# Making a pair's normalised rows on ScalarE and GpSimd instead of VectorE in the attention loop of a fused transformer block

## The chip, the cores and the metric

The kernel runs as one launch on one core of a Trainium2 chip. The metric is the device time of the launch in microseconds, the median of three runs. A core has five engines that run their own instruction queues in order and meet at semaphores: TensorE (PE in the rows, PEld its weight load), VectorE (DVE), ScalarE (ACT), GpSimd (POOL) and SyncE (SP, which only starts transfers here).

## The reference

The reference embeds 16 images of 16 patches each and joins them with 128 text tokens per image, so a batch element has 144 rows of 192 numbers. Then comes attention with 12 heads, and a mixture of 8 experts of which each row takes 2. What the change touches is the second normalisation and what feeds the router.

```python
def _layernorm(x, axis=-1, eps=1e-05):
    m = jnp.mean(x, axis=axis, keepdims=True)
    v = jnp.var(x, axis=axis, keepdims=True)
    return (x - m) / jnp.sqrt(v + eps)
...
    h = jnp.concatenate([h, txt], axis=1)
    h = h + _L0_attn_ref(_layernorm(h, axis=-1), L0_attn_w_attn, L0_attn_b_attn, L0_attn_w_proj, L0_attn_b_proj)
    h = h + _L0_ffn_ref(_layernorm(h, axis=-1), L0_ffn_router_w, L0_ffn_w1, L0_ffn_w2)
```

The router computes `logits = x @ router_w.T`, a softmax and the top two; each chosen expert computes `gelu(toks @ w1e) @ w2e`, and the results are added back with their weights.

## The kernel before

**Stages.** The image tokens and the first normalisation come first (to about 60 us of the profiled execution), then the attention (to about 232 us), then the experts, in slots of 256 or 128 routed rows. The attention runs in eight steps (`STEPS`) of two batch elements each: step 0 by itself, steps 1 to 6 as a loop whose body holds two steps, and step 7 by itself (`attention`, line 358). Every engine has its own function `step` with the order of its work written out by hand; nothing is reordered by a planner.

**A step.** A step k handles batch element n = 2k+1 in its first half and n = 2k+2 in its second. For each there are: scores and image scores on TensorE (lines 570, 580); row maxima of them on VectorE (`maxima`, `image_maxima`); the negated maxima through TensorE (`minus_max`, line 591) and ScalarE (`aux`, line 973); the transposed scores (line 600); exponentials on ScalarE (`exps`, lines 982 and 984); the value products (`values`, line 621); and, one half later, the weighted sums in three parts (`weighted`, lines 639 and 641). VectorE divides these in four parts (`normalise`): a stream transpose (line 1274), a reciprocal (1276), a second transpose (1278) and the division (1283), which lets the next value products begin, since they write the same bank. `out_project` (line 653) and `residual` (line 1290) add the attention's result to the rows h1. In between, the projections of the next two elements are computed in six chunks (`chunk`, line 567), each of which ScalarE (`half`, lines 965 and 968) and VectorE (`low`, lines 1240 and 1242) split into a high and a low f16 part.

**The post path.** In step k the finished pair i = k-1 is prepared for the experts. `post_stats` (lines 1295 to 1301) makes mean and variance on VectorE; GpSimd takes the power -0.5 (`powers`, line 1671). `post_rows` makes the normalised rows on VectorE: part 0 the rows in f32 (line 1310), part 1 their f16 high halves (line 1316), part 2 the low halves (lines 1317 and 1318). Then `post_t` transposes them on TensorE (lines 662 to 664), `post_x2` copies them out on ScalarE (line 1001), `post_router` multiplies them by the router (line 671), and `route` on VectorE picks experts and places; `post_pos` (line 1369 on) needs ScalarE's `post_exp` and TensorE's `post_rank`. GpSimd copies the rows (`rows_twice`, lines 1752 and 1753) and scatters them to memory (`scatter`, line 1759, counted by `row_st`). The next `chunk(k+2, 2)` on TensorE waits for `dv_place`, which line 1369 counts.

**Weights.** During the attention the experts' weights are loaded by SyncE (`weights`), split into f16 halves by ScalarE (`split_high`, line 1012) and GpSimd (`split_low`, line 1768); a buffer is loaded again once GpSimd has read it.

**Waits.** `wait_alone` is a wait for the constants and then the one named. A `Link` counts VectorE's or GpSimd's own instructions where one needs the one before; `link.per` is their number in a loop body.

## Time and profile before

| | |
|---|---|
| median of 3 runs | 414.3 us (414.21 to 414.99) |
| the profiled execution | 414.41 us, its span 412.4 us |
| TensorE busy | 348.3 us (84%) |
| VectorE busy | 268.1 us (65%) |
| ScalarE busy | 202.3 us (49%) |
| GpSimd busy | 218.1 us (53%) |

The span is the time from the first to the last recorded instruction; the profiled execution's own time is what the runs are compared by. A busy share is a mean over stages that differ, so the argument goes by the rows of the attention alone.

The table of 40 slices of the page shows where TensorE was busy (each digit tenths of a slice of 10.3 us) and which clock it was granted:

```profile
PE   0896579798888888888888789979999999999980
DVE  3989545738898989888888795935445454545430
PEclk9999668969999999999999999999999999999995
```

The attention is about slices 6 to 22; TensorE's clock there is at its higher level but for the end of step 0.

### The profile page before, as it was taken

The numbers are of one execution on the slowest core, as the hardware profiler recorded it, in microseconds if no ns is written. First come the engines' busy times: TensorE is split into PE (matmuls) and PEld (weight loads), VectorE is DVE, ScalarE is ACT, GpSimd is POOL, SyncE is SP. The second block draws the span as 40 slices with busy tenths as digits, with TensorE's granted clock in tenths as the row PEclk, the third lists the DMA queues.
The fourth block names the chain that finished last, engine by engine and source line by source line (L and its number), as shares of the span: only waits on it lengthen the run. The fifth ranks groups of instructions, "written<-read, shape, count | busy, mean of one in ns | idle before, by whom it ended". The sixth has DMA issues, their size and how long they took to land. (4 is left out here: it accounts for less than half of the span.)

```text
span 412.4 us, 13450 instructions
## 1 busy us (share of the span) xinstructions
PE 348.3 (84%) x4716; PEld 281.2 (68%) x4716; DVE 268.1 (65%) x841; ACT 202.3 (49%) x438; POOL 218.1 (53%) x286
## 2 busy tenths in 40 slices
PE   0896579798888888888888789979999999999980
PEld 0795346465655565665666579769999999999860
DVE  3989545738898989888888795935445454545430
ACT  4435225655655565656562376643635445464320
POOL 4764203633465656656574277754655556545632
PEclk9999668969999999999999999999999999999995
DMA  8974101450414141414101313344544454334221
GB/s 239 256 179 108 64 2 27 115 150 3 135 62 137 58 134 58 134 58 134 58 0 60 101 49 120 137 99 69 75 73 67 63 79 70 53 48 49 31 30 19
DMA packets 29327, 35.07 MB, mean 85 GB/s; under 512 B 3602, under 2 KB 25539, under 8 KB 29283
## 3 DMA queue, kind: packets, MB, share of 16 engines
q1 hardware_dynamic: 20931, 26.32, 22.5%
q0 software_dynamic: 8352, 8.14, 13.3%
q8 instruction: 30, 0.49, 0.5%
q14 instruction: 14, 0.11, 0.1%
HBM read 22.54 MB, written 11.91 MB: 84 GB/s over the span
## 5 line engine op out<-in xcount | busy, mean ns | idle before, releaser
L821 PE MATMUL bank<-area,w1s 128*128 128x256 f16 (+1 forms) x750 | 83.5, 265 | 2.1 <-ACT area L1097 1.4
L1090 ACT ACTIVATE area<-bank 128x512 f16<-128x512 f32 (+1 forms) x75 | 42.3, 564 | 70.5 <-PE bank L821 67.0
L821 PEld LDWEIGHTS bank<-area,w1s 128*128 x750 | 69.0, 98 | 11.6 <-issue 2.7
L836 PE MATMUL bank<-w2s,area 128*128 x828 | 73.1, 246 | 0.7 <-DVE xt L1523 0.6
L836 PEld LDWEIGHTS bank<-w2s,area 128*128 128x128 f16 x828 | 66.4, 98 | 3.5 <-issue 1.0
L1505 DVE TENSOR_TENSOR area<-area 128x512 f16<-128x512 f32 (+1 forms) x75 | 46.2, 643 | 29.7 <-ACT area L1091 29.6
L1759 POOL DMA_INDIRECT routed_rows<-area x36 | 37.0, 1026 | 41.7 <-DVE area L1380 31.6
L1829 POOL DMA_INDIRECT out<-xt,area x25 | 40.3, 1613 | 33.8 <-DMA out<-xt,area 20.8
L1829 POOL DMA_INDIRECT out<-xt x21 | 34.0, 1619 | 30.3 <-DMA out<-xt 20.7
L567 PE MATMUL bank<-xt,wqk 128*128 (+1 forms) x255 | 42.7, 305 | 0.8 <-DVE xt L1227 0.8
L1091 ACT ACTIVATE area<-bank 128x512 f32<-128x512 f32 (+1 forms) x75 | 42.0, 560 | 0.0
L982 ACT ACTIVATE area<-bank 128x432 f32<-128x432 f32 x64 | 30.5, 538 | 19.5 <-PE bank L608 19.5
L1252 DVE TENSOR_REDUCE area<-bank 128x3 f16<-128x432 f32 x64 | 35.8, 602 | 4.9 <-PE bank L577 4.9
L1744 POOL COPY area<-xt 128x128 f16 (+1 forms) x48 | 13.7, 324 | 41.0 <-PE bank L629 36.9
L567 PEld LDWEIGHTS bank<-xt,wqk 128*128 128x128 f16 x255 | 23.1, 103 | 11.0 <-issue 2.0
L1768 POOL TENSOR_TENSOR w1s<-stage,w1s 128x768 f32 (+1 forms) x16 | 26.0, 1644 | 5.1 <-ACT w1s L1012 5.1
L653 PE MATMUL bank<-wp,area 128*128 128x192 f32 x108 | 21.9, 341 | 6.7 <-DVE area L1240 5.8
L1240 DVE SCALAR_TENSOR_TENSOR area<-bank,bq,area 128x288 f16<-128x288 f32 x26 | 13.3, 512 | 21.1 <-ACT area L965 21.1
L639 PE MATMUL bank<-area 128*128 128x144 f32 x96 | 23.7, 329 | 1.2 <-DVE area L1265 1.2
L1671 POOL TENSOR_TENSOR rs<-ve,nhalf 128x2 f32<-128x2 f32 (+1 forms) x13 | 11.5, 887 | 24.5 <-DVE ve L1301 9.7
L653 PEld LDWEIGHTS bank<-wp,area 128*128 128x128 f32 x108 | 17.5, 194 | 7.7 <-DVE area L1240 6.5
L965 ACT ACTIVATE area<-bank,bqlo,cst 128x288 f16<-128x288 f32 x26 | 15.7, 607 | 13.5 <-PE bank L567 13.5
(249 smaller groups left out, 653.9 us busy)
## 6 DMA issues: line engine op xcount, KB each, us to landing
stage<-a_w SPq DMA_DIRECT2D x16, 384.0 KB, 3.3
stage<-a_w SPq DMA_DIRECT2D x16, 192.0 KB, 3.2
area<-routed_rows SPq DMA_DIRECT2D x12, 196.0 KB, 2.5
w2s<-a_tok_w SPq DMA_DIRECT2D x3, 720.0 KB, 13.3
routed_rows<-area SPq DMA_DIRECT2D x9, 196.0 KB
xt<-routed_rows SPq DMA_DIRECT2D x9, 196.0 KB, 3.1
h<-a_txt SPq DMA_DIRECT2D x2, 768.0 KB, 14.5
area<-a_w SPq DMA_DIRECT2D x8, 192.0 KB, 3.3
```

The costliest lines, as they stand in the source:

```text
L567: last = mm(bank[first_bank(i, c)][:, 0:2 * S], wqk[:, k, c, :], xt[:, t, cols], start=n == 0, stop=n == 4)
L653: last = mm(bank[u][:, 0:D], src(j), wp[:, j, :], start=j == 0, stop=j == HJ - 1)
L821: last = mm(o, w, xe[q][:, t, 0:rows], start=n == 0, stop=n == 4)
L836: last = mm(bank[7][:, D * h:D * h + D], g[q][:, at:at + P], w, start=f == 0 and k == 0 and g is gh, stop=f == FC - 1 and k == 1)
L982: last = actf(pt[u].rearrange("p (j c) t -> p j c t", c=4)[:, :, c, :], by_j(2 + c), ACT.Exp, scale=DH ** -0.5)
L1090: actf(chunks_of(gh[q], b, rows), src, ACT.Gelu_apprx_tanh)
L1091: actf(chunks_of(g32[b], 0, rows), src, ACT.Gelu_apprx_tanh).then_inc(ac_g, 1)
L1252: last = v.tensor_reduce(mmax[u][:, c, 0:HJ], by_j(2 + c), AX, ALU.max)
L1505: v.tensor_tensor(chunks_of(gl[q], b, rows), chunks_of(g32[b], 0, rows), chunks_of(gh[q], b, rows), ALU.subtract).then_inc(dv_gl, 1)
L1759: g.indirect_dma_start(routed[:, :], bass.IndirectOffsetOnAxis(ap=at[:, u, k:k + 1], axis=0), rows[:, u, k, :], None).then_inc(row_st, 16)
L1768: g.tensor_tensor(lo, staged[n], hi, ALU.subtract).then_inc(po_split, 1)
L1829: g.indirect_dma_start(out[:, :], bass.IndirectOffsetOnAxis(ap=xr[s % 8][:, h, ROW_ID:ROW_ID + 1].bitcast(U32), axis=0), yb[s % 4][:, h, : ...
```

## The change

- VectorE's `post_stats` moves behind the last part of `normalise`, in steps 1 to 6 it doesn't stand between its parts any more, and `low(k+1, ., 4)` moves behind it too. It also writes the mean times -1 (`mneg`).
- GpSimd multiplies `mneg` by the power -0.5 (`nb`), behind a wait for its own power, before it counts `po_rs`.
- In steps 1 to 6 VectorE makes no rows. ScalarE makes them (`rows_high`): for each of the two tiles one activation of h1 into the f16 rows and one into `xn32` in f32, both with `nb` as bias and `rs` as scale. GpSimd subtracts (`rows_low`) to get the low halves, ahead of `rows_twice`. `halved` chooses whom TensorE and GpSimd wait for.
- TensorE's `post_t` moves from before the second half's scores to between parts 0 and 1 of the weighted sums, and `post_router` from there to behind part 2.
- ScalarE's `split_high(k+1, 1)` moves into the first half, `post_x2` behind `split_high(k+1, 2)`, and `half(k+2, ., 1)` ahead of the last exponential.
- Step 7 and the rows behind the loop are made by VectorE as before; step 0 has only the new orders. `link.per` falls from 40 to 36.

```diff
@@ -129,6 +129,8 @@
         mv = sb("mv", [P, NT, 2], F32)
         ve = sb("ve", [P, NT], F32)
         rs = sb("rs", [P, NT], F32)
+
+        mneg, nb = ve[:, 8:10], rs[:, 8:10]
         bst = sb("bst", [P, 2, 10, 6], F32)
         bst_tiles = bst[:].rearrange("p u k s -> p (u k) s")
         xn32 = sb("xn32", [P, 2, D], F32)
@@ -250,7 +252,7 @@
         ld_txts = [sem(f"ld_txt{i}") for i in range(2)]
         ld_tws = [sem(f"ld_tw{i}") for i in range(len(GROUPS))]
         (ac_xg, ac_wf, ac_lh, dv_lh, pe_wf) = [sem(n) for n in ("ac_xg", "ac_wf", "ac_lh", "dv_lh", "pe_wf")]
-        ac_h0, dv_few, ac_mT, ac_y, ld_bq, po_sm, dv_gate = [sem(n) for n in ("ac_h0", "dv_few", "ac_mT", "ac_y", "ld_bq", "po_sm", "dv_gate")]
+        ac_h0, dv_few, ac_mT, ac_y, ld_bq, po_sm, dv_gate, po_hl, po_pw, ac_row = [sem(n) for n in ("ac_h0", "dv_few", "ac_mT", "ac_y", "ld_bq", "po_sm", "dv_gate", "po_hl", "po_pw", "ac_row")]
         ld_stage = [sem(f"ld_stage{i}") for i in range(4)]
 
         (pe_tt, pe_tm, pe_xt, pe_P, pe_S, pe_A, pe_V, pe_ST, pe_PV, pe_OP, pe_T, pe_R, pe_K, pe_cnt, pe_few, pe_mT, pe_up,
@@ -307,6 +309,13 @@
         def risen(s, q):
 
             return 2 if s < EARLY else 3 * q
+
+        def halved(eng, i):
+
+            if isinstance(i, int):
+                eng.wait_ge(dv_hl, i - (STEPS - 3))
+            else:
+                wait_alone(eng, po_hl, i + 1)
 
         def chunks_of(buffer, b, rows):
 
@@ -655,7 +664,7 @@
 
             def post_t(i, b, rows=rowb):
 
-                pe.wait_ge(dv_hl, i + 1)
+                halved(pe, i)
                 for u in range(2):
                     o = bank[b][:].bitcast(F16)[:, 3 * P * u:3 * P * u + 3 * P]
                     r = rows[:, u, 0, 0:D].bitcast(F16)
@@ -759,9 +768,6 @@
                 out_project(n - 1, 0, lambda j: ot[0][:, j, 0:TXT])
                 if last_:
                     return
-                if not first:
-                    pe.wait_ge(dv_st, k * 6 + 12)
-                    post_t(k - 1, 1)
 
                 n = k * 2 + 2
                 pe.wait_ge(dv_st, k * 6 + 12)
@@ -770,9 +776,11 @@
                 image_scores(n, 0, 1 - par)
                 weighted(n - 1, 1, 0)
                 if not first:
-                    post_router(k - 1, 1)
+                    post_t(k - 1, 1)
                 weighted(n - 1, 1, 1)
                 weighted(n - 1, 1, 2)
+                if not first:
+                    post_router(k - 1, 1)
                 minus_max(n, 0)
                 chunk(k + 2, 0)
                 scores_t(n, 0, 1 - par)
@@ -1004,6 +1012,17 @@
                 act.wait_ge(dv_l, i + 1)
                 actf(r.pr, r.lg, ACT.Exp).then_inc(ac_sm, 1)
 
+            def rows_high(i):
+
+                wait_alone(act, po_rs, i + 1)
+                wait_alone(act, row_st, i * 64)
+                r = rowb[:, :, 0, 0:D].bitcast(F16)
+                for u in range(2):
+                    t = h1[:, bass.ds(i * 2 + u, 1), :].rearrange("p a d -> p (a d)")
+                    actf(r[:, u, 0:D], t, ACT.Identity, bias=nb[:, u:u + 1], scale=rs[:, u:u + 1])
+                    last = actf(xn32[:, u, :], t, ACT.Identity, bias=nb[:, u:u + 1], scale=rs[:, u:u + 1])
+                last.then_inc(ac_row, 1)
+
             def split_high(e, n):
 
                 size, dst, k, at = PARTS[n]
@@ -1035,6 +1054,7 @@
                     split_high(0, 1)
                 elif not last_:
                     split_high(k + 1, 0)
+                    split_high(k + 1, 1)
                 if not last_:
                     half(k + 1, 1 - par, 3)
                 aux(n, 1)
@@ -1052,8 +1072,6 @@
                 image_sums(n - 1, 0)
                 if not last_:
                     value_rows(n, 1)
-                    if not first:
-                        post_x2(k - 1, 1)
                 if last_:
                     nc.scalar.preload_act_table(ACT.Gelu_apprx_tanh)
                     return
@@ -1061,8 +1079,13 @@
                     split_high(0, 2)
                     split_high(0, 3)
                     split_high(1, 0)
-                for part in range(1, 4):
-                    split_high(k + 1, part)
+                    split_high(1, 1)
+                else:
+                    rows_high(k - 1)
+                split_high(k + 1, 2)
+                if not first:
+                    post_x2(k - 1, 1)
+                split_high(k + 1, 3)
                 n = k * 2 + 2
                 aux(n, 0)
                 exps(n, 0, 0)
@@ -1070,8 +1093,8 @@
                 half(k + 2, par, 0)
                 exps(n, 0, 2)
                 exps(n, 0, 3)
+                half(k + 2, par, 1)
                 exps(n, 0, 4)
-                half(k + 2, par, 1)
                 image_sums(n - 1, 1)
                 value_rows(n, 0)
                 if not first:
@@ -1298,6 +1321,7 @@
                 for u in range(2):
                     last = v.bn_aggr(mv[:, k + u, :], bst[:, u, 0, :])
                 link(last)
+                v.tensor_scalar(mneg, mv[:, k:k + 2, 0], -1.0, None, ALU.mult)
                 v.tensor_scalar(ve[:, k:k + 2], mv[:, k:k + 2, 1], EPS_LN, None, ALU.add).then_inc(dv_var, 1)
 
             def post_rows(i, part, before, rows=rowb, k=0):
@@ -1447,12 +1471,12 @@
                 if not last_:
                     low(k + 1, 1 - par, 3)
                 at = normalise(n - 1, 0, 1, at)
+                at = normalise(n - 1, 0, 2, at)
+                normalise(n - 1, 0, 3, at)
                 if not first and not last_:
                     post_stats(k - 1)
-                at = normalise(n - 1, 0, 2, at)
                 if not last_:
                     low(k + 1, 1 - par, 4)
-                normalise(n - 1, 0, 3, at)
                 if last_:
                     few()
                     block_values(n, 1)
@@ -1460,12 +1484,7 @@
                         rows_at = post_rows(k - 1, part, rows_at if part else None)
                     residual(n - 1, 0)
                     return
-                if not first:
-                    rows_at = post_rows(k - 1, 0, None)
                 low(k + 1, 1 - par, 5)
-                if not first:
-                    rows_at = post_rows(k - 1, 1, rows_at)
-                    post_rows(k - 1, 2, rows_at)
                 block_values(n, 1)
                 r = None
                 n = k * 2 + 2
@@ -1497,7 +1516,7 @@
                         r = route(k - 1, part, r, 1)
                     post_pos(k - 1, 0)
 
-            link.per = 40
+            link.per = 36
             attention(step, dve, link)
 
             def low_g(s, q, b, rows=SR):
@@ -1746,11 +1765,17 @@
 
             def rows_twice(i, rows=rowb):
 
-                wait_alone(pool, dv_hl, i + 1)
+                halved(pool, i)
                 for k in range(2):
                     src = cst[:, C_TID:C_TID + 2 * NT].rearrange("p (t k) -> p t k", k=2)[:, bass.ds(i * 2, 2), k:k + 1]
                     g.tensor_copy(rows[:, :, k, ROW_ID:ROW_ID + 1].bitcast(I32), src)
                 g.tensor_copy(rows[:, :, 1, 0:D], rows[:, :, 0, 0:D]).then_inc(po_row, 1)
+
+            def rows_low(i):
+                wait_alone(pool, ac_row, i + 1)
+                r = rowb[:, :, 0, 0:D].bitcast(F16)
+                g.tensor_tensor(r[:, :, D:2 * P], xn32[:, :, P:D], r[:, :, P:D], ALU.subtract)
+                g.tensor_tensor(r[:, :, 2 * P:3 * P], xn32[:, :, 0:P], r[:, :, 0:P], ALU.subtract).then_inc(po_hl, 1)
 
             def scatter(i, rows=rowb, at=two.pos):
                 wait_alone(pool, dv_pos, i + 1)
@@ -1777,12 +1802,15 @@
                 image_rows(k * 2 + 2, 0)
                 if not first:
                     wait_alone(pool, dv_var, k)
-                    powers(0, 2).then_inc(po_rs, 1)
+                    powers(0, 2).then_inc(po_pw, 1)
+                    wait_alone(pool, po_pw, k)
+                    g.tensor_tensor(nb, mneg, rs[:, 0:2], ALU.mult).then_inc(po_rs, 1)
                 else:
                     split_low(0, 0)
                     split_low(0, 1)
                 image_rows(k * 2 + 3, 1)
                 if not first:
+                    rows_low(k - 1)
                     rows_twice(k - 1)
                 else:
                     split_low(0, 2)
```

## Rows read from the trace of the kernel before

**Rows 1.** Stretches, busy us by engine, granted clock, DMA: steps 2 and 6

```profile
112.16:133.42 21.26, 18.73 (x346) 12.76 (x345) 18.09 (x60) 12.18 (x28) 13.01 (x18) 1.00 0.32 96
197.30:218.70 21.40, 18.59 (x347) 12.77 (x345) 18.34 (x61) 12.18 (x28) 12.83 (x18) 1.00 0.08 28
```

**Rows 2.** Waits of TensorE, 90 to 220 us: total us, times, longest

```profile
PE bank L629 <- DVE area L1283: 9.4, 12, 1.3
PE bank L653 <- DVE area L1240: 5.8, 6, 1.0
```

**Rows 3.** Timeline of TensorE in step 2: start, us, instruction, idle before

```profile
115.76 0.23 PE L594 MATMUL bank<-negid,area 128*128 128x128 f16 x1
...
120.16 0.68 PE L629 MATMUL bank<-wv,xt 128*128 128x192 f16 x5 [1.27 <-DVE area L1283]
...
122.31 0.22 PE L662 MATMUL bank<-id,area 128*128 128x128 f16 x1
...
122.74 0.38 PE L577 MATMUL bank<-area 32*128 32x144 f16 x12
...
124.17 0.41 PE L671 MATMUL bank<-rw,area 128*128 128x8 f16 x10
124.43 0.49 PE L639 MATMUL bank<-area 128*128 128x144 f32 x2
...
126.06 0.23 PE L594 MATMUL bank<-negid,area 128*128 128x128 f16 x1
...
132.72 0.78 PE L567 MATMUL bank<-xt,wqk 128*128 x5
```

**Rows 4.** Timeline of VectorE in step 2

```profile
116.86 0.23 DVE L1276 RECIPROCAL area<-area 128x14 f32<-128x14 f32 x1
...
119.41 0.60 DVE L1283 TENSOR_TENSOR area<-bank,area 128x432 f32<-128x432 f32 x1
...
120.63 0.52 DVE L1242 SCALAR_TENSOR_TENSOR area<-bank,bq,area 128x288 f16<-128x288 f32 x1
...
132.24 0.17 DVE L1369 TENSOR_TENSOR area<-bank,cst 128x16 f32<-128x16 f32 x1
```

**Rows 5.** Timeline of VectorE in step 7, division uninterrupted

```profile
223.73 0.65 DVE L1278 STREAM_TRANSPOSE area<-area 128x448 f32<-128x448 f32 x1
224.41 0.61 DVE L1283 TENSOR_TENSOR area<-bank,area 128x432 f32<-128x432 f32 x1
```

**Rows 6.** Timeline of VectorE and GpSimd in step 1, statistics and power

```profile
95.71 0.55 DVE L1295 BATCH_NORM_STATS2 bst<-h 128x6 f32 x2
...
96.58 0.17 DVE L1301 TENSOR_SCALAR ve<-mv 128x2 f32<-128x2 f32 x1
...
96.90 0.70 POOL L1671 TENSOR_TENSOR rs<-ve,nhalf 128x2 f32<-128x2 f32 x1 [7.06 <-DVE ve L1301]
```

**Rows 7.** Groups by shape on GpSimd: busy us, mean ns of one

```profile
L1752 POOL CAST area<-cst 128x2 int32 x12 | 1.8, 185 | 0.5
L1710 POOL TENSOR_TENSOR w1s<-w1s 128x384 f16<-128x384 f32 x2 | 1.7, 864 | 0.0
L1711 POOL TENSOR_TENSOR wv<-w1s,wv 128x192 f16<-128x192 f32 x2 | 1.2, 586 | 0.0
```

**Rows 8.** Timeline of ScalarE in step 2

```profile
120.44 0.29 ACT L997 ACTIVATE area<-area 128x48 f32 x1
...
130.40 0.63 ACT L965 ACTIVATE area<-bank,bqlo,cst 128x288 f16<-128x288 f32 x1
```

**Rows 9.** Timeline of ScalarE in step 0

```profile
75.66 0.34 ACT L991 ACTIVATE area<-bank 128x192 f32<-128x192 f32 x1 [0.38 <-PE bank L629]
...
81.92 0.84 ACT L1012 ACTIVATE w2s<-stage 128x768 f16<-128x768 f32 x1 [3.32 <-DMA stage<-a_w]
```

**Rows 10.** Groups by shape on ScalarE: busy us, mean ns of one

```profile
L965 ACT ACTIVATE area<-bank,bqlo,cst 128x288 f16<-128x288 f32 x26 | 15.7, 607 | 13.5 <-PE bank L567 13.5
L1012 ACT ACTIVATE w1s<-stage 128x768 f32 x12 | 10.0, 834 | 0.0
```

## The prediction

> **What bounds the kernel now.** I read the page first: the edit touches only the eight attention steps (about 69 to 232 us of a 412.4 us span) and some shared helpers, so the experts behind them are left alone, and what the attention gains or loses moves the end one for one (the experts follow it in series). The table by stretch, cut at the first scores of each step, gives the looped step: 21.26 us, TensorE busy 18.73 at a granted clock of 1.00, VectorE 18.09, ScalarE 12.18, GpSimd 13.01 [rows 1]. The six looped steps are alike (the last takes 21.40), so one stands for all. TensorE is nearest to the bound, and the waits say what its missing 2.5 us are: 9.4 us in 12 times before the value products, behind VectorE's division (line 1283), and 5.8 us in 6 times before the second output projection, behind the last half of the projection (line 1240) [rows 2]. The rest is the short wait before the transposes.
>
> All times of a step are counted below from M = 115.76 us, where TensorE issues the first maxima matmul of the step (minus_max, line 594) [rows 3]. Before: value products at M+4.40 after 1.27 us idle, transposes M+6.55, second scores M+6.98, router M+8.41, weighted parts 1 and 2 from M+8.67, second minus_max M+10.30 [rows 3]. From the first scores to each minus_max TensorE has no gap but those named, so M+10.30 is what I must re-derive; the next step begins 10.96 us later.
>
> **Part 1, the chain uncut.** Now bn_stats, aggregation and ve lie between the reciprocal (ends M+1.33) and the second stream transpose, and a projection half waits before the division, which starts at M+3.65 [rows 4]. Without them the transpose starts 0.04 after the reciprocal and the division 0.03 after the transpose, as the last step shows (223.73+0.65, then 224.41) [rows 5]: transpose to M+2.0, division M+2.03 to 2.63. The value products are then bound by TensorE's own queue, and the 1.27 us are gone. What is late next is the last projection half: VectorE's line 1242 runs at M+4.87 to 5.39 [rows 4], since ScalarE hands it over only then, and the second scores wait for it. The output projection waits for the half before that one, which now comes behind the statistics (M+3.7 plus 0.52, M+4.2); value products and projection took 2.15 us in all (120.16 to 122.31) [rows 3], of which the projection is some 1.2, so it ends by M+5.4 and isn't last. So scores move from M+6.98 to about M+5.5. This would be worth 1.4 us a step, less the 0.4 us of the six transposes that move behind them.
>
> **Part 2, the rows on other engines.** VectorE loses two normalisings, a cast and two subtractions, and gains one 128x2 scaling (0.09). It isn't last at either minus_max afterwards, so that alone is worth nothing. What counts is when the rows reach TensorE, because post_t now stands between weighted parts 0 and 1, and everything behind it (parts 1 and 2, the router, minus_max, then ScalarE's copy of the maxima, the transposed scores, the exponentials) waits with it. The chain:
> - statistics start at M+2.6. Line 1295 to line 1301 takes 0.87 (95.71 to 96.58) [rows 6]; the new product by -1 stands there, ve 0.09 behind it and 0.17 long: M+3.73.
> - GpSimd wakes 0.15 later (96.75 to 96.90) [rows 6] and the power takes 0.70: M+4.58.
> - The wait on its own semaphore and the product nb don't show in the trace. Bounds: 0.19 (the 128x2 cast) [rows 7] and 0.70 (a 128x2 power) [rows 6]; I take 0.45 for both together: M+5.03.
> - ScalarE is free of its earlier work at M+4.97 (line 997 ends) plus the value copy's 0.34 with overlap, about M+5.17 [rows 8, 9]; so it starts at M+5.2 and nb isn't last unless it takes the upper bound (+0.1). It also waits for the last scatter; VectorE waited for the same one at this time of the step, and the waits list nothing for it, so I take nothing.
> - Four activations of 128x192 with bias and scale as operands. Line 965 is such a one with 288 columns, 0.607; 96 columns less at 0.84 ns (0.34 for 192, 0.834 for 768) leave 0.527 [rows 9, 10]. Line 965 at 130.40 is followed after 0.47 by the next (0.63 long): the overlap is some 0.13, so they start 0.40 apart [rows 8]. 3 x 0.40 + 0.53 = 1.73: M+6.93. Ends: 1.4 if each costs what a pointer-free one does (4 x 0.34), 2.1 with no overlap (4 x 0.527).
> - GpSimd wakes (0.15) and subtracts 128 and 256 columns. Its f16-from-f32 subtractions cost 0.586 for 192 and 0.864 for 384 [rows 7], so 1.45 ns a column over 0.31: 0.49 + 0.68 less 0.04 of overlap = 1.13: M+8.2. Ends 0.86 (as one of 384) and 1.35.
> - TensorE starts post_t at M+8.3. Its slot is free at M+5.5 plus 1.43 (scores to router before) = M+6.9, so it stands for 1.35 us, as long as the wait that part 1 removed.
>
> Then 0.4 for the transposes (122.31 to 122.74), 1.63 for weighted parts 1 and 2 (124.43 to 126.06), 0.26 for the router [rows 3]: minus_max at **M+10.59 instead of M+10.30, a loss of 0.29 us**. ScalarE's copy for the router (post_x2) ends near M+9.6, before the router's turn. Its split (k+1, 1) goes into the first half, where it has idle time before its third projection half; GpSimd's rows_twice and splits move 1.5 us later, and SP's next weight loads with them; GpSimd has 8 us of idle time a step [rows 1], spent waiting for the scatter's positions, which come after M+16.65. These cost nothing; without that cover each is a wait of the same length. Identity with two operands is what line 965 runs already, so no table is loaded.
>
> On GpSimd the rows give 1.13 us for 384 columns in two instructions. The Trainium skill ("GPSIMD Engine Reference", 3.1 Elementwise and 4.1 Engine selection) speaks against such a move: a two-input operation is about two times slower there than on VectorE, at some 2.6 cycles an element and 1.2 GHz. By that rate alone 384 columns are an estimated 0.83 us, the rows come 0.3 sooner, and the whole change would be -0.7 us; the rows' own fixed part, paid twice, is why I don't take it. On ScalarE the skill ("ScalarE: Activation LUTs", What ACT_TABLE_LOAD costs) gives 186 ns + 0.833 ns a column + 93 ns for each pointer operand, with 93 ns of overlap: 1.85 us for the four, by which the loss would be 0.4 us a step; the row's own overlap is larger.
>
> **Part 3, half(k+2, 1) ahead of the last exponential.** Line 965 at 130.40 comes 0.41 earlier (the exponential's share of the queue), so the second output projection, which waits for it, comes 0.4 earlier [rows 2, 8]. But chunk(k+2, 2) behind it waits for dv_place, and VectorE makes place at 132.24 to 132.41, behind ScalarE's value copy and the router's exponential, whose turn is unchanged; chunk's matmuls ran at 132.72, its weights some 0.15 earlier [rows 3, 4]. So the 0.4 us end in a new wait there. I take 0.05 (between 0 and 0.15).
>
> **Outside the loop.** Step 0 has no rows but has part 1: ScalarE waited 0.38 for the value products until 75.66, and its splits behind that release GpSimd's, which release the weights' load that it waits 3.32 us for at 81.92 [rows 9]. Value products about 1.2 earlier let this chain start 0.5 earlier (the 0.38 and an overlap of 0.13): -0.5 us, between 0 and -0.6. The last step and the tail have three more 128x2 scalings on VectorE's path to the division and the rows: +0.2 us, between 0 and 0.3.
>
> **The sum.** 6 x (0.29 - 0.05) = +1.4, -0.5, +0.2: +1.1 us on the profiled execution's 414.41 us (a span of 412.4 and 2.0 around it). The median of the three runs is 414.30, so 415.4 us.
>
> **Rivals.**
> 1. *The rows come in time enough (faster).* The gain of part 1 is real and only the stand at post_t eats it. Sum zero is at rows on TensorE by M+8.1, 0.2 before my value. If the activations run at the lower end (1.4), nb is a cast (0.2), and the subtractions cost 0.95, they are there at about M+7.6: minus_max at M+9.9, -0.4 a step, 6 x -0.46 - 0.3 = -3.1: 411.2 us. For it: all steps are short and some overlap; against it: the two pointer operands cost line 965 visibly.
> 2. *The chain is longer (clearly slower).* Five hand-overs between engines, each taken at 0.1 to 0.15, no overlap of the activations (2.1): rows at M+8.95, minus_max at M+11.24, 6 x 0.89 - 0.3 = +5.0: 419.3 us.
> 3. *The stand swaps place only.* Rows within 0.1 of M+8.1 and part 3 worth 0.1: 414.3 us, no change; VectorE's lost 2 us of work a step show as idle time.
> 4. *The changed order does nothing at all, since TensorE is work-bound:* excluded in the main, 1.27 us of idle time a step stand in the rows; folded into 3.
>
> **How the numbers follow.** Forecast (rows M+8.2 to M+8.7) 0.45, rival 1 0.27, rival 2 0.10, rival 3 0.18. What a measurement tells from no change is about 0.2%, 0.83 us. Slower by more needs rows after M+8.24: 0.38 of the forecast's case and rival 2, 0.48. Faster by more needs rows before M+7.96: rival 1 and a little of 3, 0.28. The rest, 0.24, is within. The range for eight in ten, leaving out the far ends of rivals 1 and 2: 411.9 to 418.2. The likeliest case's own range is 414.8 to 417.8.
>
> **What the profile after will show.** Right: no idle time before the value products; scores at about M+5.5; TensorE's wait before the transposes over 1 us, released by GpSimd's subtraction; ScalarE's four activations at M+5.2 to M+6.9; a new wait before chunk (k+2, 2) behind place; looped steps of 21.5 us. Wrong: a wait at the transposes under 0.8 us, or second scores that don't move, or a clock under 1.00 in the loop.

## The result and the profile after

The changed kernel takes 420.27 us (median of four runs, 415.98 to 422.36) against 414.64 us before (four runs, 414.21 to 416.81): a ratio of 1.012 [1.006, 1.018] (in brackets, here and below, the 95% interval). The ratios are taken from the runs within 1.5% of the fastest of their kernel, so they aren't quite the quotients of the medians. Run again more often, below, it is 1.015 [1.011, 1.019]. Forecast were 415.4 us, with a range up to 418.2: too low, and the range missed it. The profiled execution is the fastest of the four, 415.98 us, its span 413.9.

The page after: busy time of each engine, then the granted clock in 40 slices.

```profile
span 413.9 us, 13486 instructions
PE 350.4 (85%) x4716; PEld 281.9 (68%) x4716; DVE 265.8 (64%) x820; ACT 213.2 (52%) x462; POOL 223.7 (54%) x304
PEclk9999579989999999699999999999999999999995
```

VectorE has 2.3 us less work, ScalarE 10.9 and GpSimd 5.6 more, as it was meant. New is a digit in the last row: a 6 in the slice that starts at 165.6 us, in the middle of the loop, where before had only 9s.

The table by stretch, as [rows 1], for a stretch of 21.26 us about step 2:

```profile
112.16:133.42 21.26, 18.69 (x346) 12.99 (x345) 17.20 (x56) 13.86 (x33) 14.28 (x22) 1.00 0.32 94
```

TensorE's busy time and clock there are those of before (18.73 at 1.00): this step has neither won nor lost.

TensorE's waits, called stands here and below (time in which it is idle), from 90 to 220 us (us in total, times, longest), as [rows 2]:

```profile
PE bank L671 <- POOL area L1778: 8.1, 6, 1.4
PE bank L638 <- DVE area L1306: 4.1, 4, 1.0
...
PE bank L662 <- DVE area L1263: 0.9, 2, 0.6
```

The value products (line 638 now) have lost their wait in the step's first half and keep it in the second, the second output projection (662) has lost nearly all of its own, and the transposes (671) have got a new one of 1.35 us behind GpSimd's subtraction: 8.1 us in 6 times.

TensorE's timeline in step 2, as [rows 3]. Its first minus_max gives M = 114.13.

```profile
114.13 0.23 PE L603 MATMUL bank<-negid,area 128*128 128x128 f16 x1
...
117.10 0.58 PE L638 MATMUL bank<-wv,xt 128*128 128x192 f16 x5
...
119.60 0.48 PE L586 MATMUL bank<-area 32*128 32x144 f16 x12
...
122.56 0.22 PE L671 MATMUL bank<-id,area 128*128 128x128 f16 x1 [1.37 <-POOL area L1778]
...
124.76 0.22 PE L603 MATMUL bank<-negid,area 128*128 128x128 f16 x1
...
131.06 0.79 PE L576 MATMUL bank<-xt,wqk 128*128 x5
```

Second scores at M+5.47, transposes at M+8.43, second minus_max at M+10.63: the steps of the working, within 0.15 us each. The chain to them, on VectorE, ScalarE and GpSimd, as [rows 4, 8]:

```profile
117.70 0.16 DVE L1325 TENSOR_SCALAR ve<-mv 128x2 f32<-128x2 f32 x1
...
118.02 0.73 POOL L1690 TENSOR_TENSOR rs<-ve,nhalf 128x2 f32<-128x2 f32 x1 [0.78 <-DVE ve L1325]
118.90 0.20 POOL L1807 TENSOR_TENSOR rs<-ve,rs 128x2 f32<-128x2 f32 x1
...
119.35 0.55 ACT L1022 ACTIVATE area<-h,rs 128x192 f16 x1
119.80 0.53 ACT L1023 ACTIVATE xn<-h,rs 128x192 f32 x1
...
120.67 0.53 ACT L1023 ACTIVATE xn<-h,rs 128x192 f32 x1
...
121.35 0.43 POOL L1777 TENSOR_TENSOR area<-xn,area 128x128 f16<-128x128 f32 x1 [1.48 <-ACT xn L1023]
121.74 0.67 POOL L1778 TENSOR_TENSOR area<-xn,area 128x256 f16<-128x256 f32 x1
```

**Where the time is.** The way from the first minus_max of step 1 to that of step 7 took 127.45 us before (94.46 to 221.91). Here it takes 130.34 (92.64 to 222.98), and 2.1 us of the 2.9 more are one step: step 4 takes 23.59 (156.91 to 180.50) where its neighbours take 21.45. The table by stretch, cut finely in that step (the second stretch ends with the stand before the transposes), and the transposes and what follows on TensorE's timeline:

```profile
160.00:163.90 3.90, 3.62 (x51) 2.50 (x48) 3.15 (x13) 3.84 (x12) 1.69 (x5) 1.00 0.00 0
163.90:165.30 1.40, 0.09 (x4) 0.00 (x0) 1.40 (x4) 0.82 (x2) 1.06 (x2) 1.00 0.00 0
165.30:168.00 2.70, 2.66 (x26) 1.64 (x26) 0.16 (x1) 1.22 (x2) 2.56 (x5) 0.58 0.00 0
168.00:171.00 3.00, 3.00 (x56) 1.76 (x51) 2.50 (x13) 0.29 (x1) 3.00 (x3) 0.50 0.49 141
```

```profile
165.34 0.22 PE L671 MATMUL bank<-id,area 128*128 128x128 f16 x1 [1.35 <-POOL area L1778]
...
168.98 1.38 PE L576 MATMUL bank<-xt,wqk 128*128 x5
```

The granted clock is 1.00 until the stand, and behind it 0.58 and 0.50: TensorE's clock has gone from its higher to its lower level (2.4 to 1.2 GHz). The five projection matmuls take 1.38 us instead of the 0.79 of step 2. The forecast had counted the stand at its length alone.

### The profile page after: what moved, and what is told of

Its sections match the earlier page's. It is cut to its first block and busy times, and to the rows that moved or that the text cites. A ratio compares the mean times of both kernels' runs of the same rounds, so it can differ in the third digit from the quotient of the medians.

```text
span 413.9 us, 13486 instructions
## 1 busy us (share of the span) xinstructions
PE 350.4 (85%) x4716; PEld 281.9 (68%) x4716; DVE 265.8 (64%) x820; ACT 213.2 (52%) x462; POOL 223.7 (54%) x304
## 5 line engine op out<-in xcount | busy, mean ns | idle before, releaser
L829 PEld LDWEIGHTS bank<-area,w1s 128*128 x750 | 68.9, 98 | 11.9 <-issue 2.9
L576 PE MATMUL bank<-xt,wqk 128*128 (+1 forms) x255 | 43.8, 311 | 1.5 <-DVE xt L1250 0.8
L1763 POOL COPY area<-xt 128x128 f16 (+1 forms) x48 | 12.1, 292 | 25.0 <-PE bank L638 20.7
L513 PE MATMUL bank<-w2s,area 120*109 120x192 f32 x64 | 14.0, 377 | 10.3 <-ACT area L947 10.3
L650 PE MATMUL bank<-area 128*32 128x144 f32 x384 | 22.2, 304 | 0.0
```

What stands on the lines that cost most here:

```text
L576: last = mm(bank[first_bank(i, c)][:, 0:2 * S], wqk[:, k, c, :], xt[:, t, cols], start=n == 0, stop=n == 4)
L829: last = mm(o, w, xe[q][:, t, 0:rows], start=n == 0, stop=n == 4)
```

## Experiments

All are the changed kernel with one edit or a few, but for half_alone, which is the kernel before with one. Each was timed beside the kernel before on the same chip, whose median was 414.1 to 415.1 us.

### The changed kernel again (no edit)

> The changed kernel as it stands, to see how its times spread. Theory A (TensorE's clock): at the 1.35 us stand before the transposes the granted clock falls to its lower level in some steps of some executions and costs 2 us each time, so the times spread over 415 to 423 us and go with the mean clock (0.956 at 416, 0.93 at 420). Theory B (the chain of rows alone costs the time): the runs agree within 1 us near 416, whatever the clock says.

418.67 us against 414.64, a ratio of 1.015 [1.011, 1.019], 12 runs from 416.25 to 423.92. Its mean granted clock goes with its time, from 0.962 in the fastest run to 0.925 in the slowest. The profiled execution, of 422.0 us, has three long steps in the loop: first minus_max at 93.83, 115.32, 138.82, 160.27, 182.99, 204.44 and 227.82, so 21.49, 23.50, 21.45, 22.72, 21.45, 23.38. The table by stretch, the first two from minus_max to minus_max in the first of the long steps, the other two around the stand of the last, and TensorE's timeline behind that stand:

```profile
115.32:126.99 11.67, 10.02 (x177) 6.68 (x174) 7.76 (x22) 7.46 (x17) 8.55 (x17) 0.88 0.10 31
126.99:138.82 11.83, 11.27 (x179) 7.76 (x175) 9.17 (x35) 6.47 (x15) 5.60 (x6) 0.83 0.49 143
...
209.00:212.80 3.80, 2.51 (x40) 1.54 (x38) 3.54 (x8) 3.18 (x8) 2.07 (x7) 1.00 0.00 0
212.80:216.00 3.20, 3.15 (x26) 1.88 (x26) 0.18 (x1) 1.22 (x2) 3.04 (x5) 0.53 0.00 0
```

```profile
212.85 0.22 PE L671 MATMUL bank<-id,area 128*128 128x128 f16 x1 [1.32 <-POOL area L1778]
...
212.97 0.26 PE L673 MATMUL bank<-id,area 128*128 128x128 f16 x1
213.02 0.31 PE L671 MATMUL bank<-id,area 128*128 128x128 f16 x1
```

Here the fall can be seen from one matmul to the next: the first transpose behind the stand takes 0.22 us, the third 0.26, the fourth 0.31. Not every stand has one: the same 1.37 us at 147.25 is followed by a step of 21.45. The three long steps are 5.2 us over 21.47 each, of the 7.6 us by which this execution's span exceeds that of before (420.0 to 412.4). The runs of the kernel before spread as widely (409.10 to 417.64, and their clock too goes with their time), so other falls belong to both kernels. The profiles show some outside these six steps: in this one the granted clock is 0.57 from 281 to 285 us, among the experts.

### fill: matmuls into the stand

```diff
                 if not first:
+                    for _ in range(18):
+                        mm(bank[1][:, 0:P], id16[:], id16[:], start=True, stop=True)
                     post_t(k - 1, 1)
```

> The changed kernel with 18 matmuls of 128x128 f16 (about 1.0 us, a result nobody reads, in the bank that the transposes overwrite) put before the transposes of a looped step, into the stand. The stand for the rows keeps its length, only TensorE is busy in it. Theory A: the clock no longer falls there, the spread goes, 413.5 to 415 us in every run, looped steps of 21.4 us. Theory B: nothing changes, 416 to 422 us as in the changed kernel.

415.06 us, a ratio of 0.999 [0.996, 1.002]. The products keep TensorE at work until 0.26 us before the rows are there; everything behind comes when it came:

```profile
121.39 1.18 PE L780 MATMUL bank<-id 128*128 128x128 f16 x18
...
122.83 0.22 PE L671 MATMUL bank<-id,area 128*128 128x128 f16 x1 [0.26 <-POOL area L1780]
```

With M = 114.39 the second minus_max comes at 125.03, M+10.64, as without them. No step of the loop is long: 21.30 to 21.48, the last 21.05. Over all 12 runs the mean granted clock is 0.952 to 0.970, where the changed kernel has 0.924 to 0.962. The times still spread, from 412.9 to 416.9 us, so not every run came within the 413.5 to 415 that were expected; the kernel before spreads as widely. So of the changed kernel's 4.0 us over before, 3.6 are the falls of the clock (418.67 to 415.06), and the order of work itself makes next to no difference in all: six steps of the loop take 0.8 us more than before (128.21 to 127.45), and step 0 takes 1.3 less (22.77 to 24.09). This is the experiment that settles the miss.

### fill_nine: half as many

The same with `range(9)`.

> The changed kernel with 9 instead of 18 matmuls before the transposes: TensorE works half a microsecond and then stands 0.8 us for the rows. If any work in the stand is enough, or a stand of 0.8 us is short enough: as with 18, about 415 us, no fall in the loop (mean clock 0.96). If the clock needs the stand filled: falls remain in some steps and the times lie between, 416 to 419 us.

414.72 us, 1.003 [0.999, 1.006]; no fall in the loop of the profiled execution. The matmuls leave a stand:

```profile
120.67 0.68 PE L780 MATMUL bank<-id 128*128 128x128 f16 x9
...
122.10 0.22 PE L671 MATMUL bank<-id,area 128*128 128x128 f16 x1 [0.76 <-POOL area L1780]
```

The stand needn't be filled, only broken: 0.76 us of it did no harm.

### no_low: GpSimd's subtractions left out

This kernel leaves out the low halves of the looped rows; a copy of two columns stands in their place.

```diff
-                g.tensor_tensor(r[:, :, D:2 * P], xn32[:, :, P:D], r[:, :, P:D], ALU.subtract)
-                g.tensor_tensor(r[:, :, 2 * P:3 * P], xn32[:, :, 0:P], r[:, :, 0:P], ALU.subtract).then_inc(po_hl, 1)
+                g.tensor_copy(r[:, 0:1, D:D + 2], xn32[:, 0:1, P:P + 2]).then_inc(po_hl, 1)
```

> The changed kernel without GpSimd's two subtractions in the loop (the low f16 halves of the normalised rows of the looped pairs are left out; one copy of 2 columns stands for them). The chain to the transposes gets 0.9 us shorter. If that chain sets the step: the stand shrinks to 0.4 us, second minus_max at M+9.7, looped steps of 20.5 us, and 409.5 to 411.5 us; with the stand that short the clock should fall seldom. If the chain isn't the bound: 415 us or more.

409.01 us, 0.985 [0.979, 0.990]. The stand is 0.28 to 0.49 us, the second minus_max comes at M+9.75 and a step takes some 20.5. The chain through GpSimd is what TensorE stands for, and its 0.9 us are worth 0.9 us a step, as the working has it, with the falls gone on top.

### mid_t and late_t: the transposes further back

mid_t puts post_t behind part 1 of the weighted sums, late_t behind part 2, the router behind chunk(k+2, 0). late_t also moves ScalarE's post_x2 behind `split_high(k+1, 3)` and leaves the second `normalise` uncut too, `route` behind it. Below is TensorE's part of late_t.

```diff
                 weighted(n - 1, 1, 0)
-                if not first:
-                    post_t(k - 1, 1)
                 weighted(n - 1, 1, 1)
                 weighted(n - 1, 1, 2)
                 if not first:
-                    post_router(k - 1, 1)
+                    post_t(k - 1, 1)
                 minus_max(n, 0)
                 chunk(k + 2, 0)
+                if not first:
+                    post_router(k - 1, 1)
```

> The changed kernel with the transposes one place later, between the second and the third weighted part; the rest as in the change. The rows come at M+8.4, the slot at M+7.7. If the stand sets the step, it shrinks from 1.37 to 0.5 us, second minus_max at M+10.1 instead of M+10.63, looped steps of 20.8 us, and the clock should no longer fall in the loop: 411 to 413 us. If the clock falls at any wait for GpSimd, or the gain ends behind VectorE's one-hot as with the later place: 415 us or more.

> The changed kernel with the transposes behind all three weighted parts and the router behind the next projection chunk (ScalarE's copy for the router behind its last split, VectorE's second division uncut, ahead of the router's work). The rows reach TensorE at M+8.4 and its turn for them comes at M+8.5, so the stand should be gone. If the stand is what eats the gain of the uncut chain: second minus_max at M+8.9 instead of M+10.6, looped steps of 20.1 us, 407 to 409 us, and no fall of the clock in the loop. Rival (VectorE or ScalarE is the bound behind it): the wait comes back before the transposed scores or before the value products, steps of 21 us or more, 413 us or more.

415.12 us, 1.003 [0.998, 1.008], and 414.51 us, 1.000 [0.996, 1.004]: neither is the gain that was expected. (The profiled execution of mid_t is its fastest, 409.99 us.) Both do what they are for: the stand is 0.53 us and none, the second minus_max comes at M+10.1 and M+9.0 instead of M+10.63, and no step of the loop shows a fall. And both give it back in the second half, which takes 11.4 (10.8 in one step) and 11.9 to 12.4 us instead of 10.7 to 10.9. In it TensorE now has stands that are longer than the one that was taken away, mid_t's before the value products and late_t's before the matmuls of `post_rank`, each in five of the six steps. In the profiled executions the clock doesn't fall behind any of them (the rows are mid_t's and then two of late_t, the last of these the stretch from minus_max of step 1 to that of step 7, whose granted clock is 1.00; mid_t's is 1.00 too):

```profile
104.06 0.58 PE L638 MATMUL bank<-wv,xt 128*128 128x192 f16 x5 [1.40 <-DVE area L1306]
...
107.22 0.17 PE L688 MATMUL bank<-area,up 128*128 128x8 f16 x1 [1.50 <-DVE scrap L1374]
...
91.55:219.04 127.49, 112.39 (x2070) 78.29 (x2067) 115.03 (x336) 80.52 (x188) 80.76 (x122) 1.00 0.26 81
```

Why the second half is longer shows where VectorE's and GpSimd's timelines of late_t are laid beside each other:

```profile
145.54 0.85 DVE L1367 TENSOR_TENSOR area<-area 128x16 f32<-128x16 f32 x1
146.31 1.67 DVE L1368 CAST area<-area 128x4 f32<-128x4 uint32 x1
148.01 0.86 DVE L1370 TENSOR_TENSOR area<-cst,area 128x32 f32<-128x32 f32 x1
...
143.11 3.24 POOL L1787 TENSOR_TENSOR w1s<-stage,w1s 128x768 f32 x2
146.31 1.64 POOL L1787 TENSOR_TENSOR w2s<-stage,w2s 128x768 f32 x1
147.91 0.91 POOL L1787 TENSOR_TENSOR w2s<-area,w2s 128x384 f32 x1
```

Three operations of 16, 4 and 32 columns, 0.15 to 0.2 us by themselves, end at 146.39, 147.98 and 148.87; GpSimd's weight subtractions end at 146.35, 147.95 and 148.82. Each small one ends 0.03 to 0.05 behind one of GpSimd's: it had to wait for it. The Trainium skill has this ("SBUF — State Buffer", Who interferes with whom): the two engines share a pair of ports under an exclusive lock, held for a whole instruction, and VectorE needs it where both inputs lie in SBUF or for a cast or copy in a two-port mode. The trace agrees, and the operations beside them that have one input or one in PSUM keep their time (a stream transpose 0.65 us from 143.63, a division 0.61 from 144.31). The kernel before shows it in its 128x4 cast (0.94 us from 128.02, beside a GpSimd subtraction that ends at 128.93), and the changed kernel in step 2, VectorE and then GpSimd:

```profile
127.20 1.12 DVE L1370 TENSOR_TENSOR area<-cst,area 128x32 f32<-128x32 f32 x1
...
126.62 1.66 POOL L1793 TENSOR_TENSOR w2s<-stage,w2s 128x768 f32 x1
```

### one_input and late_one: GpSimd's split as a cast

```diff
-                g.tensor_tensor(lo, staged[n], hi, ALU.subtract).then_inc(po_split, 1)
+                g.tensor_copy(lo, staged[n]).then_inc(po_split, 1)
```

one_input has this alone, late_one has it on top of late_t. Both leave out the low halves of the experts' weights; the full numbers stand in their place.

> The changed kernel with GpSimd's split of the experts' weights as a cast of the same size instead of the two-input subtraction (the low halves of the weights are left out, the full numbers stand in their place). Theory: VectorE's small two-input operations of the router wait while GpSimd's subtraction runs (the 128x32 comparison takes 1.12 us, and ends where GpSimd's ends). Then it takes 0.18 us here, the wait of 0.65 before the rank matmuls goes, and the steps get 0.0 to 0.2 us shorter: 415 to 418.5 us, since the stand and the clock stay. Rival (VectorE's operation is slow of itself): 1.1 us as before.

> The kernel with the transposes behind all weighted parts, and GpSimd's split of the experts' weights as a cast of the same size instead of the subtraction (low halves of the weights left out, the full numbers in their place). With the subtractions its steps took 21.4 us: 1.6 us won before the second minus_max, 1.7 us lost behind it, where VectorE's 128x16 subtraction took 0.84 us, its 128x4 cast 1.67 us and its 128x32 comparison 0.86 us, each to the end of one of GpSimd's subtractions. If these ends are the cause: 0.13 to 0.18 us each here, no waits before the chunk and the rank matmuls, steps of 20.2 us, 406.5 to 408.5 us. If the late router is the cause (a chain of VectorE that is long of itself): steps of 21 us or more and 412 us or more.

417.26 us, 1.008 [1.004, 1.012], and 406.46 us, 0.986 [0.979, 0.993]. In one_input line 1370 takes 0.18 us and the second half 10.62 in undisturbed steps, 0.1 to 0.2 less; the stand before the transposes and the falls are still there, and with them half of the loss. In late_one the second half falls from 11.9 to 12.4 us to 11.05: the gain of the late transposes stays. The cast is only shorter, it holds VectorE too: line 1367 takes 0.47 us there and ends at 123.47, GpSimd's cast at 123.44.

### late_pieces and mid_pieces: GpSimd's subtractions in pieces

Late_t and mid_t with everything computed, each subtraction cut into pieces of 192 columns:

```diff
-                g.tensor_tensor(lo, staged[n], hi, ALU.subtract).then_inc(po_split, 1)
+                for c in range(0, size, 192):
+                    last = g.tensor_tensor(lo[:, c:c + 192], staged[n][:, c:c + 192], hi[:, c:c + 192], ALU.subtract)
+                last.then_inc(po_split, 1)
```

> The same late transposes, everything computed, GpSimd's split subtractions cut into pieces of 192 columns (0.5 us each instead of 1.64; GpSimd's work grows by some 1.5 us a step, of which it has idle time). If VectorE's small operations wait only for the piece that runs: the three take 0.6 us at most each, some 1 us of the lost 1.7 comes back, steps of 20.5 us, 409 to 410.5 us, faster than before and than the change. If GpSimd's queue keeps the port between pieces: no difference from the uncut pieces, 414 to 415 us.

> The transposes between the second and third weighted part, and GpSimd's split subtractions in pieces of 192 columns. With whole ones: 10.1 us to the second minus_max and 11.1 us behind it. If the pieces free VectorE: 10.1 and 10.7 to 10.8, steps of 20.9 us, 411 to 412.5 us. If not: 415 us as with whole ones.

late_pieces takes **408.2 us, 0.989 [0.982, 0.996]**, the fastest complete kernel of this study, 1.1% faster than before. GpSimd pays 0.9 us for its two large subtractions (4.11 instead of 3.24), in time that it has, and VectorE waits at most for one piece (its three small operations take 0.58 us at most):

```profile
125.61 0.54 DVE L1368 CAST area<-area 128x4 f32<-128x4 uint32 x1
126.18 0.50 DVE L1370 TENSOR_TENSOR area<-cst,area 128x32 f32<-128x32 f32 x1
...
123.03 4.11 POOL L1788 TENSOR_TENSOR w1s<-stage,w1s 128x192 f32 x8
```

The halves are 9.15 and 11.20 us on average, a step 20.35 (93.43 to 215.55 for six) instead of 21.24. mid_pieces has halves of 10.1 and 10.78 and steps of 20.81 (94.55 to 219.38), but its time, 413.17 us or 0.999 [0.995, 1.004], can't be told from no change; the 2.6 us that its loop saves in the profile are 0.6%, just beyond the end of that interval. Whether they are there in all executions stays open.

### late_pieces_fill0: matmuls into step 0's stand

late_pieces with 45 matmuls behind chunk(k+2, 0) in step 0, where TensorE stands for ScalarE's exponentials (3.55 us) and its clock is low.

> The fastest version so far (transposes behind the weighted parts, GpSimd's subtractions in pieces of 192 columns) with 45 matmuls of 128x128 (2.5 us, a result nobody reads) in step 0, where TensorE stands 3.5 us for ScalarE behind the wait for weights and the clock then runs at its lower level for 6 us. If that fall costs time on the path: the rest of step 0 gets 1 to 1.5 us shorter and 406.5 to 407.5 us come out. If not: 408.2 us as without them.

409.23 us, 0.989 [0.985, 0.993]: no gain, though the clock of that stretch went up. The tables by stretch of this kernel and of late_pieces:

```profile
80.00:91.00 11.00, 7.81 (x167) 6.50 (x164) 3.16 (x7) 5.44 (x13) 7.29 (x16) 1.00 0.60 179
```

```profile
80.00:91.00 11.00, 7.47 (x128) 5.60 (x132) 3.56 (x8) 6.17 (x14) 7.09 (x16) 0.84 0.58 176
```

From its first minus_max to that of step 1, step 0 takes 23.70 us with the matmuls and 23.31 without. In both ScalarE waits for the experts' weights there (3.62 and 3.77 us, as in [rows 9]), and in this execution it waits 1.05 more for the next of them. So no time was won by the clock, which in late_pieces was at its lower level for 3.4 us of the step and not for the 6 that the expectation gives it. That the speed of TensorE is hidden there in every execution isn't shown: see step 0 below.

### half_alone and dve_rows: parts of the change by themselves

half_alone is the kernel before with ScalarE's projection half ahead of the last exponential. dve_rows is the changed kernel with all its new orders, but with the rows made by VectorE, in three parts between its other work, as it made them before.

```diff
                 exps(n, 0, 3)
-                exps(n, 0, 4)
                 half(k + 2, par, 1)
+                exps(n, 0, 4)
```

> The kernel before with one edit of the change alone: the projection half (k+2, 1) ahead of the last exponential of the second half. By the prediction's step the second output projection comes 0.4 us earlier and the next chunk nearly not (0.05 us): 414.0 us, no difference. By the trace of the changed kernel the way from the second minus_max to the next first one is 0.26 us shorter: looped steps of 21.0 us, 1.5 us less in all, 412.5 to 413.5 us.

> The changed kernel with the rows made by VectorE again (the three parts of before, around the last projection half), all new orders kept, the transposes between weighted parts 0 and 1. Theory of the prediction: rows are there by M+7, so there is no stand, but VectorE's maxima start 1.4 us later than in the changed kernel and end at M+10.0: second minus_max at M+10.3, as before, steps of 21.0 to 21.3 us, 412.5 to 414.5 us and no fall of the clock in the loop. Rival (the gain of the uncut chain shows as soon as the stand is gone): steps of 20.4 us and 409 to 411 us.

half_alone: 413.17 us, 0.998 [0.994, 1.002]. The second half takes 10.65 us instead of 10.96, in every step, where the forecast gave it 0.05. Two lines of the timeline say why: the end of VectorE's place (131.99 + 0.17, 132.16), and TensorE's chunk that waits for it.

```profile
131.99 0.17 DVE L1369 TENSOR_TENSOR area<-bank,cst 128x16 f32<-128x16 f32 x1
...
132.21 0.79 PE L567 MATMUL bank<-xt,wqk 128*128 x5
```

The chunk follows place after 0.05 us. Before, it came 0.31 behind place (132.41 to 132.72) [rows 3, 4]: place had been there already, and the output projection ahead of the chunk was last. That 0.31 was to be had.

dve_rows: 413.41 us, 0.996 [0.992, 1.000]. No stand at the transposes and no fall; the second minus_max comes at M+10.46, the second half takes 10.63, a step 21.01 on average (93.79 to 219.85 for six). TensorE waits in shorter pieces, 0.79 us before the second scores (at 121.07, for the projection half) and 0.44 before the weighted sums (at 122.28).

One of its twelve runs took 418.59 us at a mean granted clock of 0.936, under the lowest of the kernel before beside it (0.946), so falls of the clock aren't excluded where the stands are short.

So the new orders are worth 0.23 us a step (21.24 before) with the rows on VectorE. All of that is part 3: half_alone by itself has steps of 20.94 us (94.58 to 220.20 for six), and what dve_rows adds to it makes the first half 0.1 us longer (10.46 instead of 10.36). So the uncut chain gains nothing here, where VectorE makes the rows. Moving the rows to the other engines is what costs: it puts one stand of 1.35 us in place of these, with steps of 21.4 us even where no clock falls (fill), and the falls come with it.

## Why the prediction failed, point by point

- **The chain uncut (part 1): right.** Scores at M+5.47 (forecast 5.5), no wait before the first value products. With the rows still on VectorE and the transposes at their new place it gains nothing (dve_rows).
- **The rows on other engines (part 2): right to 0.15 us at each step.** ve ends at M+3.73 (3.73), the power's end M+4.62 (4.58), nb M+4.97 (5.03), activations M+5.22 to 7.07 (5.2 to 6.93), subtractions to M+8.28 (8.2), transposes M+8.43 (8.3), minus_max M+10.63 (10.59). The one size that was off is the activations' overlap: they start 0.43 to 0.45 apart, not 0.40. (The row that it was read from gives 0.63 less 0.47, so 0.16 and not 0.13, which is farther off still.) Here the Trainium skill ("ScalarE: Activation LUTs", What ACT_TABLE_LOAD costs) was the better guide: by its figures one such activation is an estimated 0.53 us and the distance 0.44, and the trace shows 0.53 to 0.55 and 0.44.
- **GpSimd per element.** Two subtractions of 128 and 256 columns take 0.43 + 0.67 less 0.04, 1.06 us (forecast 1.13). The rate in the Trainium skill ("GPSIMD Engine Reference", 3.1 Elementwise) gives by itself an estimated 0.83 and leaves out the fixed part of each, as argued.
- **"GpSimd's splits 1.5 us later cost nothing": wrong, though small in this kernel.** The idle time that was named as cover is GpSimd's own. Nothing was asked about who shares a port with those 128x768 subtractions. In the change it costs VectorE up to 0.9 us on one operation, most of it hidden (one_input: 0.1 to 0.2 a step). It counts as busy time: VectorE's share of a step fell from 18.09 to 17.20 us and not by the 2 us named in rival 3, and is 16.24 in one_input; with the transposes later it costs 0.6 a step (mid_t beside mid_pieces) to 1.3 (late_t beside late_one) and hid the whole gain of both.
- **Part 3: mis-sized.** 0.05 forecast, 0.31 measured (half_alone), since the chunk wasn't bound by place before. The new wait that was forecast there isn't seen in the changed kernel either: its place ends at 131.01, the chunk starts at 131.06.
- **Step 0: mis-sized.** 0.5 forecast, and from the first minus_max of step 0 to that of step 1 it is 22.38 us in the changed kernel's profile and 22.83 in the one taken again, instead of 24.09: 1.3 to 1.7. Why it is more was not tried by itself. A part may be the clock, which is at its lower level in step 0 for longer in the profile of before (mean granted clock 0.86) than in these two (0.92 and 0.93): mid_t, whose step 0 is that of the changed kernel, had 0.86 too and took 23.69. The 0.2 us for the last step and the tail can't be told from the spread: from the first minus_max of step 7 to the end it is 190.5 us before, 191.0 in the changed kernel's profile and 190.4 in fill_nine's.
- **The step that failed is the sentence "so it stands for 1.35 us, as long as the wait that part 1 removed".** In length the two are alike, and the sum took them as equal. But behind the old stand of 1.27 us the profile of before has no fall in the loop, and behind the new one there are one and three in the six steps of the two profiles, at 1.3 to 2.1 us each. The working carried TensorE's times at a granted clock of 1.00 from the rows of before into an order of work that hadn't run. "A clock under 1.00 in the loop" was named as what would make the forecast wrong, and it had neither a rival nor a price. With the stand filled (fill) the kernel takes 415.06 us, where the forecast has 415.4; that they lie so near is partly luck, since part 3 and step 0 were taken too small as gains and the splits too cheap. The 0.83 us that a measurement was to tell from no change were too few as well: the kernel before spreads over 8.5 us, and with 12 runs beside it the intervals are still some 0.4% (1.6 us) to either side.
- **Rivals.** Rival 2 gives nearly the time that came (419.3) by another cause: its rows at M+8.95 did not come, they were at M+8.28. Rival 3, only a change of place, is what fill shows. Rival 1 is nearest to no_low, whose chain is shorter by what it leaves out. Its own sum was off: from activations of 1.4 and subtractions of 0.95 the rows come at M+7.7 (5.2 + 1.4 + 0.15 + 0.95), minus_max at M+10.1, and the sum is 412.4 and not 411.2.

Why no fall is seen behind a stand of 1.27 us before the value products and some behind one of 1.32 to 1.37 before the transposes, isn't shown. The length alone hardly is the reason: no fall is seen behind mid_t's stands of 1.40 us before the value products and late_t's of 1.50 before `post_rank`, ten in all, and six behind the eighteen before the transposes in the profiles of the changed kernel and one_input. What is left beside chance is the place of the stand and what runs before and behind it, and that was not tried by itself. Seen are only these. In the loop, falls with stands of 1.32, 1.35 (twice) and 1.37 before the transposes, and with 1.31 and 1.36 in one_input, none with the other stands at that place, and none, in the profiled executions of fill_nine, mid_t and no_low, with stands of 0.3 to 0.8 there. Outside the loop, in step 7 of late_pieces_fill0, one with a stand of only 0.98 us before the value products (granted clock 0.53 from 219.30 to 222.90 us).

## What to carry to other kernels

Price a moved stand of TensorE by more than its length, and look for its clock in the profile after: in the two profiles of the changed kernel one stand of 1.35 us cost 1.3 to 2.1 us more each time the clock fell behind it, and nine matmuls whose result nobody reads took that away. Stands of 1.40 and 1.50 us at other places cost only their length in the executions that were profiled. Before long GpSimd operations are moved beside VectorE's small ones, look whether those have two inputs in SBUF or are casts; where they do and are on the path, cut GpSimd's into pieces. And to say that a step "waits for place", look how soon it follows place: 0.31 us behind it is a step that something else held.

## What the runs showed that was not expected

- A stand of 1.32 to 1.37 us before the transposes, in a loop where TensorE is busy for 88% of the time (18.69 of 21.26 us) went with a fall of its clock in some steps and not in others of the same execution.
- Stands of 1.40 us (mid_t) and 1.50 us (late_t) at other places of the same loop went without one.
- A VectorE cast of 4 columns took 1.67 us beside a GpSimd subtraction of 1.64, and at most 0.58 beside the same subtraction in pieces of 192 columns.
- Cutting GpSimd's 768 columns into four costs 0.43 us (4.11 for eight pieces, 3.24 for two).
